# Weighing 20 of 64 scan steps with time on partitions

**Profile.** How to read it: one execution, slowest core, us unless ns; L and a number is a source line. 1 busy time by engine, 2 the same in 40 slices (tenths; PEclk the granted TensorE clock), 3 DMA queues, 4 the chain that set the end, 5 groups by cost and what they waited for, 6 DMA issues and landing times.

```text
span 912.2 us, 12054 instructions
## 1 busy us (share of the span) xinstructions
PE 750.5 (82%) x3652; PEld 301.4 (33%) x3652; DVE 721.2 (79%) x1133; ACT 491.6 (54%) x598; POOL 420.0 (46%) x539
## 2 busy tenths in 40 slices
PE   6369999999999999988899954957776677677883
PEld 3112222222222222245678852412222222224421
DVE  4589999999999999746511116789999999998667
ACT  3227877777777777853333223865342343232664
POOL 3526633333333333103767771068968879671000
PEclk9669999999999999986999986959988989999997
DMA  5632222222222223112023313054533534430131
GB/s 132 201 118 56 53 56 58 58 53 57 53 58 58 54 55 99 43 48 70 24 70 110 99 64 99 16 185 151 167 131 117 179 122 157 150 106 0 47 93 46
DMA packets 56571, 80.10 MB, mean 88 GB/s; under 512 B 18804, under 2 KB 34600, under 8 KB 56520
## 3 DMA queue, kind: packets, MB, share of 16 engines
q1 hardware_dynamic: 43906, 64.60, 23.5%
q0 software_dynamic: 9728, 11.59, 4.7%
q10 hardware_dynamic: 2886, 3.25, 1.1%
HBM read 63.56 MB, written 12.45 MB: 83 GB/s over the span
## 4 chain that ended last, share of the span: by engine, by line
PE 54%; DVE 21%; issue 11%; POOL 5%; ACT 4%; DMA 2%; SPq 1%; DVEq 0%; ACTq 0%; POOLq 0%
PE pair L1565 13%; PE pair L1640 13%; PE pair L1559 9%; DVE arena L1412 7%; DVE arena L1406 6%; PE pair L1755 3%; POOL picked_d L706 3%; PE pair L1881 2%; PE pair L1767 2%; POOL arena L691 1%; DVE arena L1150 1%; ACT xres L308 1%; PE pair L1700 1%; PE pair L1587 1%; DVE ln_stats L278 1%
## 5 line engine op out<-in xcount | busy, mean ns | idle before, releaser
L1150 DVE TENSOR_REDUCE arena<-pair 128x1 f32<-128x512 f32 x512 | 327.1, 685 | 16.3 <-PE pair L1561 13.0
L818 ACT ACTIVATE arena<-pair 128x1024 f32<-128x1024 f32 x256 | 248.1, 1021 | 86.2 <-PE pair L1565 86.2
L759 POOL TENSOR_TENSOR arena<-arena 128x1024 f32<-128x1024 f32 x64 | 150.1, 2360 | 83.7 <-DVE arena L1406 44.5
L1406 DVE TENSOR_TENSOR_SCAN arena<-pair,arena 128x1024 f32<-128x1024 f32 x64 | 146.0, 2282 | 0.4 <-POOL arena L759 0.3
L995 ACT ACTIVATE pair<-arena,alog 128x1024 f32<-128x1024 f32 x64 | 71.4, 1117 | 134.3 <-DVE arena L1406 134.3
L1881 PE MATMUL pair<-arena,ident 128*128 128x512 f32 x256 | 131.0, 637 | 13.6 <-DVE arena L1418 11.7
L1640 PE MATMUL pair<-arena 128*32 128x512 f32 x1024 | 136.7, 606 | 0.6 <-ACT arena L818 0.6
L1565 PE MATMUL pair<-arena 99*128 99x512 bf16 x512 | 134.9, 386 | 1.4 <-DMA arena<-arena 1.2
L1559 PE MATMUL pair<-arena 64*128 64x512 bf16 x256 | 102.8, 402 | 21.5 <-DVE arena L1150 11.8
L1561 PE MATMUL pair<-arena 64*128 64x512 bf16 x256 | 102.9, 402 | 0.0
L585 POOL TENSOR_TENSOR arena<-arena 128x8 bf16<-128x8 f32 x32 | 6.3, 198 | 182.5 <-DVE arena L1153 182.5
(11 more groups left out here) (276 smaller groups left out, 939.8 us busy)
## 6 DMA issues: line engine op xcount, KB each, us to landing
arena<-b_rows_d SPq DMA_DIRECT2D x64, 512.0 KB, 4.2
arena<-in_L_ffn_w SPq DMA_DIRECT2D x16, 256.0 KB, 3.1
arena<-q_parts_d SPq DMA_DIRECT2D x32, 96.0 KB
arena<-q_parts_d POOLq DMA_DIRECT2D x32, 96.0 KB, 2.3
arena<-k_parts_d SPq DMA_DIRECT2D x32, 96.0 KB
arena<-xT SPq DMA_DIRECT2D x12, 256.0 KB
head_out_d<-arena SPq DMA_DIRECT2D x126, 18.0 KB
picked_d<-zero ACTq DMA_DIRECT2D x4, 512.0 KB
```

The lines of the kernel that those rows point to most:

```text
L759: g.tensor_tensor(dBu[:, k % HRING, :], du[:, q, :], Bs[:, k % HRING, :], ALU.mult)\
L818: sc.activation(probs[:, kt % NPROB, :], st_pair[kt % 2][:, :], ACT.Exp, scale=SCALE)\
L1150: v.reduce_max(mx[:, mslot, n // 2, n % 2:n % 2 + 1], ring_bank[item % 3], AX).then_inc(s_("ring_read"), 1)
L1406: v.tensor_tensor_scan(hh[:, k % HRING, :], dA_pair[k % 2][:, :], dBu[:, k % HRING, :], 0.0, ALU.mult, ALU.add)\
```

**Old kernel.**

| What | us |
|---|---|
| time, median of 3 runs | 917.71 (915.24 to 919.13) |
| time of the profiled execution | 913.83 |
| its span | 912.2 |
| TensorE busy | 750.5 (82%) |
| VectorE busy | 721.2 (79%) |
| ScalarE busy | 491.6 (54%) |
| GpSimd busy | 420.0 (46%) |
| the 64 scans on VectorE | 146.0 |
| the 64 weighings on VectorE | 76.6 |

**Computes.**

```python
D_STATE = 16
...
delta = jax.nn.softplus(delta_r @ W_dt + b_dt)
A = -jnp.exp(A_log)
deltaA = jnp.exp(delta[..., None] * A)
dBu = delta[..., None] * Bm[:, :, None, :] * u[..., None]

def step(h, inp):
    dA_t, dBu_t, C_t = inp
    h = dA_t * h + dBu_t
    y_t = jnp.einsum('bdn,bn->bd', h, C_t)
    return (h, y_t)
...
y = ys.transpose(1, 0, 2) + u * D
y = y * jax.nn.silu(res)
return y @ W_out
```

**Modification.** In five of the 16 states (3, 6, 8, 11 and 13), so in 20 of the 64 steps, C is no longer spread over the partitions. TensorE transposes the state in eight blocks of 128 x 128 into `c_pair`, so that time stands on partitions. ScalarE multiplies each block by a column of C, a scale for each partition, and writes it over the state. TensorE adds the blocks to y by products with the identity in which the weighed block is the stationary operand, which turns it back. The columns of C come once per batch from eight small products into the PSUM of y, copied by ScalarE to `c_col`. ScalarE weighs a turned step k behind the decay of step k + 2. Some semaphores are merged elsewhere, with counts to match, and that part is cut here.

```diff
@@ -45,6 +45,33 @@
 DT = DIN // P
 SCANS = B * DT * ST_N
 HRING = 4
+TURNED = (3, 6, 8, 11, 13)
+
+
+def is_turned(k):
+    return k % ST_N in TURNED
+
+
+def turned_through(k):
+    return sum(is_turned(n) for n in range(k + 1))
+
+
+def batch_of(k):
+    return k // (DT * ST_N)
+
+
+def halves_turned(k):
+    return 2 * turned_through(k) + batch_of(k) + 1
+
+
+def blocks_weighed(k):
+    return KT * turned_through(k) + batch_of(k) + 1
+
+
+def spread_through(k):
+    return k + 1 - turned_through(k)
+
+
 LOG_RATE_MAX = 80.0
 CYCLES = 3
 NET_LOADS = 22
...
@@ -248,6 +275,7 @@
         wx3 = sb("wx3", [P, DT, 104])
         wdt = sb("wdt", [P, DIN])
         alog = sb("alog", [P, DT, ST_N])
+        c_col = sb("c_col", [P, B, KT, ST_N])
         wout = sb("wout", [P, DT, C])
         sel = sb("sel", [96, 2 * ST_N, P], BF16)
         cw1, cw2, cw3, cw4 = (sb(f"cw{j + 1}", [P, n]) for j, n in enumerate((P, P // 2, P // 4, 1)))
...
@@ -995,6 +1023,21 @@
                 sc.activation(dA_pair[k % 2][:, :], delta[:, q, :], ACT.Exp, scale=alog[:, q % DT, n:n + 1])\
                     .then_inc(s_("dA_ready"), 1)
 
+            def copy_c_col(b):
+                act.wait_ge(s_("turned"), halves_turned(b * DT * ST_N))
+                sc.copy(c_col[:, b], y_pair[:, 0:KT * ST_N].rearrange("p (t n) -> p t n", t=KT))\
+                    .then_inc(s_("turned_weighed"), 1)
+
+            def weigh_turned(k):
+                b, n = batch_of(k), k % ST_N
+                for j in range(KT):
+                    if j % 4 == 0:
+                        act.wait_ge(s_("turned"), halves_turned(k) - 1 + j // 4)
+                    if j == 0:
+                        act.wait_ge(s_("turned_weighed"), blocks_weighed(k - 1))
+                    sc.activation(hh[:, k % HRING, j * P:(j + 1) * P], c_pair[:, j * P:(j + 1) * P], ACT.Identity,
+                                  scale=c_col[:, b, j, n:n + 1]).then_inc(s_("turned_weighed"), 1)
+
             decay(0)
             decay(1)
             act.wait_ge(s_("bc_rest"), 2)
...
@@ -1015,6 +1058,10 @@
                     one_minus(q + 1)
                 if k == 8:
                     bc_part2(1)
+                if k % (DT * ST_N) == 4:
+                    copy_c_col(batch_of(k))
+                if is_turned(k - 2):
+                    weigh_turned(k - 2)
 
             def copy_x3T(c):
                 act.wait_ge(s_("xT_done"), 3 * NCH + c + 1)
...
@@ -1408,7 +1455,7 @@
 
             def weigh(k):
                 dve.wait_ge(s_("h_ready"), k + 1)
-                dve.wait_ge(s_("c_ready"), k + 1)
+                dve.wait_ge(s_("c_ready"), spread_through(k))
                 v.tensor_tensor(hh[:, k % HRING, :], hh[:, k % HRING, :], c_pair[:, :], ALU.mult)\
                     .then_inc(s_("hc_ready"), 1)
...
@@ -1428,7 +1475,8 @@
                     scan(k + 1)
                 if k == 1:
                     relu(3)
-                weigh(k)
+                if not is_turned(k):
+                    weigh(k)
                 if k == 20:
                     bc_split(1)
                 if k >= ST_N and k % ST_N == 1:
...
@@ -1867,16 +1915,38 @@
             def spread_c(k):
                 at = k // (DT * ST_N) * L
                 if k % (DT * ST_N) == 0:
-                    pe.wait_ge(s_("bc_ready"), k // (DT * ST_N) + 1)
+                    pe.wait_ge(s_("bc_ready"), batch_of(k) + 1)
                 for h in range(2):
                     ins = t.matmul(c_pair[:, h * CH:(h + 1) * CH], sel[:, ST_N + k % ST_N, :],
                                    bc_parts[0:96, at + h * CH:at + (h + 1) * CH], start=True, stop=True)
                 ins.then_inc(s_("c_ready"), 1)
 
+            def turn_h(k):
+                pe.wait_ge(s_("h_ready"), k + 1)
+                for j in range(KT):
+                    ins = t.transpose(c_pair[:, j * P:(j + 1) * P], hh[:, k % HRING, j * P:(j + 1) * P], ident[:])
+                    if j % 4 == 3:
+                        ins.then_inc(s_("turned"), 1)
+
+            def turn_c(b):
+                for j in range(KT):
+                    ins = t.matmul(y_pair[:, j * ST_N:(j + 1) * ST_N], bc_parts[0:96, b * L + j * P:b * L + (j + 1) * P],
+                                   sel[:, ST_N:2 * ST_N, 0], start=True, stop=True)
+                ins.then_inc(s_("turned"), 1)
+                pe.wait_ge(s_("turned_weighed"), blocks_weighed(b * DT * ST_N))
+
+            def add_turned(k):
+                for j in range(KT):
+                    ins = t.matmul(y_pair[:, j * P:(j + 1) * P], hh[:, k % HRING, j * P:(j + 1) * P], ident[:],
+                                   start=False, stop=False)
+                ins.then_inc(s_("y_added"), 1)
+
             def add_y(k):
                 n = k % ST_N
                 if n == 0 and k > 0:
                     pe.wait_ge(s_("y_read"), k // ST_N)
+                if k % (DT * ST_N) == 0:
+                    turn_c(batch_of(k))
                 for h in range(2):
                     ins = t.matmul(y_pair[:, h * CH:(h + 1) * CH], ident[:], hh[:, k % HRING, h * CH:(h + 1) * CH],
                                    start=n == 0, stop=n == ST_N - 1)
...
@@ -1888,16 +1958,25 @@
             pe.wait_ge(s_("sp_relu"), 3)
             delta_in(3)
             for k in range(SCANS):
-                pe.wait_ge(s_("hc_ready"), k + 1)
+                if is_turned(k):
+                    pe.wait_ge(s_("turned_weighed"), blocks_weighed(k))
+                else:
+                    pe.wait_ge(s_("hc_ready"), spread_through(k))
                 if k + 1 < SCANS:
-                    spread_c(k + 1)
+                    if is_turned(k + 1):
+                        turn_h(k + 1)
+                    else:
+                        spread_c(k + 1)
                 if k == 0:
                     pe.wait_ge(s_("sp_relu"), B * DT)
-                add_y(k)
+                if is_turned(k):
+                    add_turned(k)
+                else:
+                    add_y(k)
             for c in range(NCH):
                 pe.wait_ge(s_("y_ready"), DT * (c // 2) + DT)
                 pe.wait_ge(s_("h_ready"), SCANS)
-                pe.wait_ge(s_("hc_ready"), SCANS)
+                pe.wait_ge(s_("hc_ready"), spread_through(SCANS - 1))
                 for k in range(4):
                     at = (c % 2) * CH + k * P
                     for d in range(DT):
```

More of the change, by code:

```diff
@@ L905, in last_tap @@
                 d = q % DT
-                act.wait_ge(s_("u_in_done"), q + 1)
+                act.wait_ge(s_("in_done"), 2 * q + 1)
                 sc.activation(uu[:, q, :], pair[U_PAIR[q]][:, :], ACT.Identity, bias=biasT[:, CONVB_ROW + d:CONVB_ROW + d + 1],
@@ L910, in silu_gate @@
             def silu_gate(q):
-                act.wait_ge(s_("gate_done"), q + 1)
+                act.wait_ge(s_("in_done"), 2 * q + 2)
                 sc.activation(gate[:, q, :], pair[GATE_PAIR[q]][:, :], ACT.Silu).then_inc(s_("gate_ready"), 1)
@@ L1209, in _ @@
             mask, incl, pos, keep, tw = (RW[n][:, :, :, :] for n in ("mask", "incl", "pos", "keep", "t"))
-            dve.wait_ge(s_("logits_done"), 1)
+            dve.wait_ge(s_("router_done"), 1)
             ch(v.tensor_copy(lg, bank[4][:, 0:NT * EXP].rearrange("p (t e) -> p e t", e=EXP)))
@@ L1225, in place @@
                 earlier, totals = bank[5 + 2 * w][:, 0:EXP * NT], bank[5 + 2 * w][:, EXP * NT:2 * EXP * NT]
-                dve.wait_ge(s_("places_done"), w + 1)
+                dve.wait_ge(s_("router_done"), w + 2)
                 ch(v.tensor_tensor_scan(flat(incl[:, w]), carry[:, :], totals, 0.0, ALU.mult, ALU.add))
@@ L1272, in _ @@
             ch(v.tensor_scalar(second[:, :, :], second[:, :, :], float(NTOK), -1.0, ALU.mult, ALU.add))
-            dve.wait_ge(s_("places_done"), 3)
+            dve.wait_ge(s_("router_done"), 4)
             v.tensor_copy(number_i[:, :], bank[6][:, 0:ROWS_E]).then_inc(s_("number_ready"), 1)
@@ L1686, in _ @@
             logits(2)
-            logits(3).then_inc(s_("logits_done"), 1)
+            logits(3).then_inc(s_("router_done"), 1)
             def shared_up(c):
@@ L1709, in places @@
                 t.matmul(bank[5 + 2 * w][:, EXP * NT:2 * EXP * NT], ones_b[:, :], mb, start=True, stop=True)\
-                    .then_inc(s_("places_done"), 1)
+                    .then_inc(s_("router_done"), 1)
             places(0)
@@ L1729, in _ @@
             pe.wait_ge(s_("named_ready"), 3)
-            number_slots(1).then_inc(s_("places_done"), 1)
+            number_slots(1).then_inc(s_("router_done"), 1)
             shared_up(2)
@@ L1812, in u_in @@
                                     xT[:, tokens(q, h)], start=True, stop=True)
-                last.then_inc(s_("u_in_done"), 1)
+                last.then_inc(s_("in_done"), 1)
             def gate_in(q):
@@ L1819, in gate_in @@
                                     start=True, stop=True)
-                last.then_inc(s_("gate_done"), 1)
+                last.then_inc(s_("in_done"), 1)
```

**Outcome.** Run time went down by 1.8%.

| | before | changed |
|---|---|---|
| time, median (us) | 917.77 (915.24 to 919.13, 4 runs) | 901.13 (898.61 to 903.59, 4 runs) |
| ratio | | 0.9823, interval 0.9802 to 0.9845 |
| span of the profiled execution | 912.2 | 899.5 |
| first scan to the end of the last product with the gate | 237.9 | 220.9 |
| VectorE: scans, weighings | 146.0, 76.6 | 144.0, 52.5 |

The kernel is 16.6 us faster. The page of the changed kernel first, its busy times and three of its costliest groups (line, engine, operation, shapes and count, then busy us, mean ns of one, idle time before them and its releaser). L1459 is the weighing, which the earlier trace rows has as L1412; L1038 are the new blocks on ScalarE.

A forecast was written before the change was run, and what follows sets the result against it. VectorE was taken to bound the scan stage at 3.31 us a step. Removing 20 weighings saves 22 us, less 8 us of losses, so 14 us off 917.7 us gives 904 us, range 896 to 914 us.

The forecast's parts named there:

- The main cause: Scan stage: VectorE sets the pace at 3.31 us a step; 20 weighings removed save 22 us, all on the path.
- The chain of a turned step: Transposes, ScalarE blocks, spread of C and hand-overs: 4.3 to 5.0 us beside two scans of 4.4 us; taken 0.3 us late.
- The blocks on ScalarE: Turned steps: eight 128 x 128 blocks, paced 0.33 to 0.41 us each, take 2.6 to 3.3 us.
- The start of the batches: Start of each batch: turning C holds up the first add by about 1 us, twice, 2 us in all.
- That GpSimd stays hidden: Scan, per group of sixteen steps: GpSimd needs 47 us, VectorE still 50 us, so GpSimd should not show.
- The 8 us of losses: Scan: 6 us for turned steps 0.3 us late over 20 steps, plus 2 us for turning C at batch starts.
- the 6 us for late turned steps: Scan: each of 20 turned steps taken 0.3 us late, 6 us in all.
- The way to slower: Turned steps: TensorE's lower clock and 0.45 us blocks, chain 6.3 us, 38 us stalls, about 935 us; slower by over 0.5%: 0.06.

**Why the prediction was right.**

The forecast was 904 us, 14 us faster, with a range of 896 to 914 us; 901.1 us were measured.

**The main cause was right.** VectorE set the pace of the scan with 3.31 us a step, of which the weighing by C was 1.11 us. Twenty weighings fewer are 22.2 us; they are the main cause of the gain. The stage of the scan (from its first scan to the end of the last product with the gate) became 17.0 us shorter, the whole kernel 16.6 us. With these weighings left out and nothing done in their place the kernel took 895.0 us, only 6 us less than the changed one: most of what could be had was had, and TensorE and ScalarE did the work beside the scans.

**The chain of a turned step was sized too long.** The forecast was 4.3 to 5.0 us beside two scans of 4.4 us, 0.3 us late on average, 6 us in all. It measured 3.8 us. The blocks on ScalarE were the term that was off: eight took 2.18 us, where the forecast had 2.6 to 3.3 us, from rows of blocks of that size with SBUF on both sides. A small part of that lies in the reading: those rows were sets of four, and their time divided by the count holds the end of each set. Set against set, four blocks from SBUF with a scale took 1.28 us and four from PSUM 1.14 us. So 19 of 20 weighings behind turned steps did not wait, and the twentieth waited 1.05 us, where TensorE had stood still before it. The slack was real but small: with 1.0 us more on ScalarE in each turned step the weighing came 0.34 to 0.52 us late in most of them, and the kernel took 913.1 us.

**The start of the batches was sized about right, and sat in one place.** Turning the columns of C was to cost 1 us twice. It cost 2.3 us at the start (VectorE waited 3.53 us in place of 1.21 us) and 0.2 us at the second batch (1.52 in place of 1.31 us). With the columns alone and no turned step the wait at the start was 3.89 us, and the kernel took 922.5 us, 0.2 to 0.6% more than before.

**That GpSimd stays hidden was true of the sum and not of the instructions.** The forecast set 47 us of GpSimd against 50 us of VectorE in a group. VectorE's scans waited for it no more than before (0.4 us). But in the first and third groups GpSimd now works without a break through the greater part of the group, up to its end and past it (from 633.3 to 674.9 us and from 742.7 to 784.4 us), and VectorE instructions that read SBUF alone waited behind it: the products with the gate at the ends of these two groups took 2.61 and 2.26 us instead of 1.25 us, and the copy that begins the split of C for the second batch 2.25 us instead of 0.64 us. The forecast had no such term, though the kernel before shows the wait once: the product behind that copy took 3.25 us and ended 1.08 us behind a GpSimd instruction. At the products it did no harm: with GpSimd's work halved they fell back to 1.23 us, and the kernel still took 900.9 us, because the next weighing then waited 1.34 us for TensorE. That wait belonged to the kernel before too (1.32, 1.31 and 0.80 us at the heads of its second, third and fourth groups, where y of the group before is read out and TensorE begins the next sum).

**The sum.** 22.2 us less 2.3 us for the columns, 1.05 us for the one late step, 1.6 us for the copy and 0.5 us at the heads of groups (3.9 us in place of 3.4 us) is 16.8 us; the stage shows 17.0 us. The 8 us of losses in the forecast were 5.4 us, of other kinds in part. That the sum came so near is in part luck: the 6 us for late turned steps were 1 us, and 2 us of waits that the forecast did not have (the copy, the heads of groups) stand against that.

**The way to slower did not come.** It needed blocks of 0.45 us and TensorE at its lower clock in the turned steps. The granted clock was 1.00 in the stretch from 630 to 665 us, with TensorE busier there than before (31.3 of 35 us against 24.1 us); the lower level stayed at the heads of groups, where TensorE had waited for y, and reached one turned step. There TensorE, after 6.67 us without work, was granted 0.50 (from 693 to 696 us); the transposes took 1.97 us in place of 1.04 to 1.09 us, the blocks 2.18 us as elsewhere, and the chain 5.4 us, with the weighing 1.05 us late. So the half of that way which is TensorE's lower clock was met by one step of 20, the half which is slow blocks by none.

**What stays open.** Three edits (the columns of C turned ahead of the first spread of C, the second spread of a group put ahead of its first add, and D times u added by TensorE), which one by one moved the stage by 1.5 us or less, moved it by 7.2 us together and the kernel to 892.3 us. Which pairs of them are needed was not run. Whether the columns of C moved off the path gain their 2.3 us by themselves is not shown either: the kernel took 899.2 us, with an interval that overlaps that of the changed kernel.

**What to carry to other kernels.**

Work taken off the engine that sets the pace is worth its full duration where the chain that replaces it fits beside what that engine does next, less the waits that then show on other paths (here 22.2 us were taken off and 17.0 us gained): add the chain up end to end, hand-overs included, compare it with that stretch, and probe the slack by adding work, as four more ScalarE blocks in each turned step did here (1.0 us added, about 0.45 us late). Where several waits lie side by side, at the head of a group, removing one can show nothing, since the next takes its place (a product with the gate 1.38 us shorter, the weighing behind it 1.34 us later); try the edits together before any is given up. Set-up work put on the first consumer's path was paid in full here: the columns of C, turned and copied ahead of the first add, made one wait 2.7 us longer in the kernel that had them alone, and the stage of the scan 2.6 us.

**What the runs showed of the hardware.**

- A ScalarE block of 128 x 128 that reads PSUM and applies a scale for each partition took 0.27 us in a row of eight (2.18 us). In rows of four, such blocks took 1.14 us, blocks of that size from SBUF with a scale 1.28 us, and with a bias too 1.65 us; whether the source alone makes the difference was not tried. The mean duration of one, 382 ns, is no pace: neighbours overlap.
- Eight f32 transposes of 128 x 128 took 1.04 to 1.09 us, and eight f32 products with a new stationary operand each 1.95 us, both at a granted clock of 1.00; at 0.50 the eight transposes took 1.97 us.
- A VectorE product of two SBUF tensors took 2.61 us while GpSimd was in the middle of an instruction and 1.23 us when GpSimd had none; a product of 32 x 1024 took 3.25 us, in both kernels, and 2.17 us with GpSimd's products halved, and ended 1.08 to 1.09 us behind a GpSimd instruction each time; scans and weighings, which read PSUM and SBUF, kept their 2.27 and 1.19 us beside a busy GpSimd.
- After 4.00 us with TensorE busy for 0.14 us, the next 3.80 us were granted 0.50, its lower level of 1.2 GHz, and an add took 3.78 us in place of 1.88 us. The Trainium skill (TensorE: Matmul & The Clock Gate, section "HAM oscillation — how this bites in real kernels") describes such a wait between bursts, after which each burst starts at the lower clock; the rows agree.
